# Eight slots of 4-bit-weight codes take the first layer's ring places, and eight loads move from the third stage to the last

**Profiler page.** One profiled execution on the slowest core, in us unless ns is written; L12 is line 12 of the kernel. 1 busy time (PEld: TensorE's weight loads), 2 busy tenths in 40 slices (PEclk: granted clock), 3 DMA queues, 4 the chain that ended last, 5 costly groups with the idle time before them and its releaser, 6 DMA issues.

```text
span 464.7 us, 9758 instructions; the slowest of 8 cores (456.7 to 464.7 us)
## 1 busy us (share of the span) xinstructions
PE 375.9 (81%) x3832; PEld 327.3 (70%) x3832; DVE 335.0 (72%) x509; ACT 265.7 (57%) x793; POOL 193.9 (42%) x199
## 2 busy tenths in 40 slices
PE   3939798568779947998989989989988994349996
PEld 2918787566558747897979888879978883337565
DVE  2787717576986689989889777667787775353895
ACT  1526633445467403866786887877877771253471
POOL 0453002176767422296395555546533100400552
PEclk9867889788888989999999999999999998576999
DMA  7999960223999999999999999999999879990001
GB/s 194 329 340 307 347 239 1 76 92 23 77 84 85 85 87 156 117 87 87 86 89 86 87 89 92 144 83 85 89 87 87 78 242 305 337 305 0 2 0 45
DMA packets 20577, 60.80 MB, mean 131 GB/s; under 512 B 5538, under 2 KB 6050, under 8 KB 20020
## 3 DMA queue, kind: packets, MB, share of 16 engines
q0 software_dynamic: 5760, 20.97, 53.6%
q1 hardware_dynamic: 11394, 37.08, 24.3%
q10 hardware_dynamic: 3378, 2.14, 1.9%
HBM read 122.57 MB, written 0.52 MB: 265 GB/s over the span
## 4 chain that ended last, share of the span: by engine, by line
PE 31%; DVE 14%; ACT 8%; DMA 7%; issue 2%; POOL 2%; DVEq 0%; ACTq 0%; POOLq 0%
PE g_bank L1725 10%; PE g_bank L1726 9%; DMA early<-in_f_router 7%; DVE g_bank L1502 5%; ACT g_bank L1633 4%; ACT g_E L1667 2%; PE g_bank L1780 2%; DVE WL L299 1%; PE f_bank L319 1%; PE g_bank L1798 1%; DVE g_low_INV L1484 1%; PE f_bank L321 1%; PE f_bank L320 1%; PE g_bank L1744 1%; PE g_bank L1791 1%
## 5 line engine op out<-in xcount | busy, mean ns | idle before, releaser
L1633 ACT ACTIVATE g_bank<-g_bank,tables_ST 128x128 f32<-128x128 f32 x292 | 80.4, 361 | 31.5 <-PE g_bank L1726 31.0
L299 POOL TENSOR_TENSOR WL<-ring,WH 128x512 fp32r<-128x512 f32 x49 | 66.7, 1373 | 75.7 <-ACT WH L290 75.5
L1725 PE MATMUL g_bank<-g_low_XH,ring 128*128 128x128 f16 x768 | 91.9, 219 | 7.1 <-DVE g_bank L1502 2.8
L1726 PE MATMUL g_bank<-g_low_XL,ring 128*128 128x128 f16 x768 | 91.7, 219 | 0.0
L1502 DVE TENSOR_TENSOR g_bank<-g_bank,tables_ST 128x512 f32<-128x512 f32 x117 | 76.4, 692 | 18.3 <-PE g_bank L1726 17.4
L290 ACT ACTIVATE WH<-ring 128x512 fp32r<-128x512 f32 x105 | 62.6, 627 | 42.0 <-PEq L173 14.8
L1725 PEld LDWEIGHTS g_bank<-g_low_XH,ring 128*128 128x128 fp8e4 x768 | 74.4, 98 | 11.8 <-DVE g_bank L1502 4.8
L299 DVE TENSOR_TENSOR WL<-ring,WH 128x512 fp32r<-128x512 f32 x56 | 59.7, 1098 | 23.9 <-ACT WH L290 23.7
L1726 PEld LDWEIGHTS g_bank<-g_low_XL,ring 128*128 128x128 fp8e4 x768 | 75.1, 98 | 1.1 <-issue 1.0
L1725 PE MATMUL g_bank<-g_CH,ring 128*128 128x128 f16 x512 | 62.9, 219 | 6.1 <-ACT g_bank L1633 4.6
L1502 DVE TENSOR_TENSOR g_bank<-g_bank,tables_STO 128x512 f32<-128x512 f32 x79 | 52.9, 694 | 19.4 <-PE g_bank L1726 18.9
(11 more groups left out here) (348 smaller groups left out, 790.7 us busy)
## 6 DMA issues: line engine op xcount, KB each, us to landing
ring<-in_g_stream POOLq DMA_DIRECT2D x40, 512.0 KB, 88.3
ring<-in_m_stream SPq DMA_DIRECT2D x26, 512.0 KB, 19.3
ring<-in_f_stream SPq DMA_DIRECT2D x24, 512.0 KB, 18.5
ring<-in_a_stream SPq DMA_DIRECT2D x8, 512.0 KB, 15.8
residual<-in_x SPq DMA_DIRECT2D x4, 256.0 KB, 6.9
early<-in_a_read SPq DMA_DIRECT2D x1, 1024.0 KB, 10.7
early<-in_m_read SPq DMA_DIRECT2D x1, 1024.0 KB, 4.9
early<-in_g_scale_rows SPq DMA_DIRECT2D x1, 1024.0 KB, 14.3
```

The lines of the kernel that those rows point to most:

```text
L299: eng.tensor_tensor(self.WL[n % PART_SLOTS][:, :], self.tile(name, t), f32(self.WH[n % PART_SLOTS][:, :]), ALU.subtract).then_inc(self.lo_ ...
L1633: last = act.activation(dst[:, j, :], src[:, j, :], ACT.Copy, scale=ratio(c, k)[:, j:j + 1])
L1725: pe.matmul(bank[:, cols], codes[:, cols], high[:, k, :], start=k == 0 and j == 0, stop=False, skip_group_check=True)
L1726: mm = pe.matmul(bank[:, cols], codes[:, cols], low_part[:, k, :], start=False, stop=True, skip_group_check=True)
```

**Starting point.**

- time, median of 3 runs: 467.38 us (466.22 to 467.69)
- profiled execution: 466.48 us; span of its slowest core 464.7 us (cores 456.7 to 464.7)
- busy, share of the span: PE 81%, PEld 70%, DVE 72%, ACT 57%, POOL 42%
- software DMA queue (codes): 20.97 MB, 53.6% of the 16 engines' span
- hardware DMA queue of SyncE: 37.08 MB, 24.3%
- chain that ended last: PE 31%, DVE 14%, ACT 8%, DMA 7% (nearly all of it the router's load)

**Task.**

```python
x = x + xattn(layernorm(x), ...)   # layer 1: read, 16-head attention, write; layer 2: read, silu MLP, write
x = x + gqa(layernorm(x), ...)     # 32 heads, 8 kv heads, weights are 4-bit codes with scales per 128 rows
x = x + ffn(layernorm(x), ...)     # base_w product + top-2-of-16 router over rank-64 experts

# gqa
w = (qw.astype(float32) - 8) * repeat(scales, 128, axis=0)      # q, k, v, o
# ffn
base_out = einsum('bsi,oi->bso', x, base_w) + base_b
res_hidden = einsum('bsi,ri->bsr', x, A)                        # A and router_w: "the router's load"
probs = softmax(einsum('bsi,ei->bse', x, router_w))
... top 2, renormalised, combine ...
delta = einsum('bse,bsr,eor->bso', combine, res_hidden, B)
return base_out + delta * 0.5
```

**Modification.** The order of the ring becomes an explicit list. Eight code slots take the places of the first layer's eight groups, which the second layer's groups 16 to 23 had; the second layer's last ten groups (16 to 25) then follow in places that its own first groups leave. GpSimd issues these eight code loads at the head of stage `m`, six more from tile 40 of it, and the others in stage `g` (before: 21 within `m` from tile 11, three at its end, 16 in `g`). SyncE leaves the last eight of the 24 float loads of the last layer to stage `f`. The scale rows of the output product go to the place of XH, after the last q product, instead of into `early`; `early` is thus free sooner, and the router's load is issued at tile ENDED[7] + 12 of `g` instead of after the last zero-point products. The splitting of scale rows moves to later tiles.

```diff
--- before.py
+++ after.py
@@ -85,6 +85,8 @@
 PART_CODES = CODE_TILES // CODE_LOADS * NT
 CODE_SLOTS = G_TILES // CODE_TILES
 TABLES = 5 * 16
+F_LEFT = 8
+CODES_IN_M = 14
 
 
 def gqa_tables(arena):
@@ -188,15 +190,15 @@
         self.used = nc.alloc_semaphore(name="tile_used")
         self.codes_used = nc.alloc_semaphore(name="codes_used")
 
-        self.low_of, self.freed, self.first_group, self.first_float, self.is_codes = [], [], {}, {}, []
+        self.low_of, self.first_float = [], {}
         codes, lows = 0, {False: 0, True: 0}
+        freed = {}
         for name, (dram, tiles, is_codes) in streams.items():
-            self.first_group[name], self.first_float[name] = len(self.freed), len(self.low_of)
+            self.first_float[name] = len(self.low_of)
             for g in range(tiles // (CODE_TILES if is_codes else GROUP)):
-                self.is_codes.append(is_codes)
                 if is_codes:
                     codes += CODE_TILES
-                    self.freed.append([(self.codes_used, codes)])
+                    freed[name, g] = [(self.codes_used, codes)]
                 else:
                     for t in range(g * GROUP, (g + 1) * GROUP):
                         if self.direct(name, t):
@@ -205,7 +207,15 @@
                         by_pool = self.by_pool(name, t)
                         lows[by_pool] += 1
                         self.low_of.append((self.lo_done[by_pool], lows[by_pool]))
-                    self.freed.append(self.low_of[-GROUP:])
+                    freed[name, g] = self.low_of[-GROUP:]
+        groups = {name: sum(x == name for x, _ in freed) for name in streams}
+        split = RING - groups["a"]
+        self.order = [("a", g) for g in range(groups["a"])] + [("m", g) for g in range(split)]
+        self.order += [("g", g) for g in range(groups["a"])] + [("m", g) for g in range(split, groups["m"])]
+        self.order += [("g", g) for g in range(groups["a"], groups["g"])] + [("f", g) for g in range(groups["f"])]
+        self.place = {x: q for q, x in enumerate(self.order)}
+        self.freed = [freed[x] for x in self.order]
+        self.is_codes = [name == "g" for name, _ in self.order]
         self.issued = 0
 
     def direct(self, name, t):
@@ -233,26 +243,23 @@
             for sem, count in self.freed[q - RING]:
                 eng.wait_ge(sem, count)
 
-    def load(self, eng, name):
-
-        names = list(self.streams)
-        at = names.index(name) + 1
-        end = self.first_group[names[at]] if at < len(names) else len(self.freed)
-        until = min(end + RING, len(self.freed))
+    def load(self, eng, name, left=0):
+
+        end = max(q for x, q in self.place.items() if x[0] == name) + 1
+        until = min(end + RING, len(self.order)) - left
         for q in range(self.issued, until):
             if self.is_codes[q]:
                 continue
             self.wait_free(eng, q)
-            owner = [n for n in names if self.first_group[n] <= q][-1]
-            dram, _, _ = self.streams[owner]
+            owner, g = self.order[q]
             if owner == "f":
                 self.wait_codes(eng, G_TILES - 1)
-            eng.dma_start(self.raw[q % RING][:, :, :], dram[q - self.first_group[owner], :, :, :]).then_inc(self.loaded[q % RING], 16)
+            eng.dma_start(self.raw[q % RING][:, :, :], self.streams[owner][0][g, :, :, :]).then_inc(self.loaded[q % RING], 16)
         self.issued = until
 
     def load_codes(self, eng, j):
 
-        q = self.first_group["g"] + j
+        q = self.place["g", j]
         dram, _, _ = self.streams["g"]
         self.wait_free(eng, q)
         for h in range(CODE_LOADS):
@@ -263,20 +270,20 @@
         return self.raw[q % RING][:, :, :].rearrange("p g n -> p (g n)").bitcast(dt)
 
     def wait_loaded(self, eng, name, t):
-        q = self.first_group[name] + t // GROUP
+        q = self.place[name, t // GROUP]
         eng.wait_ge(self.loaded[q % RING], 16 * self.uses(q))
 
     def wait_codes(self, eng, t):
-        q = self.first_group["g"] + t // CODE_TILES
+        q = self.place["g", t // CODE_TILES]
         eng.wait_ge(self.codes_loaded[q % RING][t % CODE_TILES * NT // PART_CODES], 16 * self.uses(q))
 
     def tile(self, name, t):
-        return self.raw[(self.first_group[name] + t // GROUP) % RING][:, t % GROUP, :]
+        return self.raw[self.place[name, t // GROUP] % RING][:, t % GROUP, :]
 
     def codes(self, t):
 
         at = t % CODE_TILES * NT
-        return self.code_bytes(self.first_group["g"] + t // CODE_TILES, F8)[:, at:at + NT]
+        return self.code_bytes(self.place["g", t // CODE_TILES], F8)[:, at:at + NT]
 
     def high(self, eng, name, t):
         n = self.first_float[name] + t
@@ -995,20 +1002,20 @@
 
         @block.gpsimd
         def _(pool):
+            for j in range(A_TILES // GROUP):
+                st.load_codes(pool, j)
             for n in range(4):
                 st.low(pool, "m", n)
             read.pool(pool)
-            codes = 0
+            codes = A_TILES // GROUP
             for n in range(4, M_TILES):
                 st.low(pool, "m", n)
-                if 2 * codes + 5 <= n - 6:
+                if codes < CODES_IN_M and n >= 40 and n % 2:
                     st.load_codes(pool, codes)
                     codes += 1
                 if JOIN_AT <= n < JOIN_AT + C * JOIN_EVERY and (n - JOIN_AT) % JOIN_EVERY == 0:
                     cols = slice((n - JOIN_AT) // JOIN_EVERY * FEAT, ((n - JOIN_AT) // JOIN_EVERY + 1) * FEAT)
                     pool.tensor_tensor(R[:, cols], R[:, cols], H[:, cols], ALU.add).then_inc(joined, 1)
-            for j in range(codes, RING):
-                st.load_codes(pool, j)
             pool.wait_ge(joined, C)
             write.pool(pool)
 
@@ -1190,14 +1197,14 @@
         ROWS_EARLY = EARLY_BYTES // (4 * P)
         SN = [ar.shared("SN0", env["early"], EARLY_BYTES), ar.sb("SN1", [P, N_QKV * 2 - ROWS_EARLY, P])]
         SNR = [ar.over(f"SN{n}", f"SNR{n}", [P, SN[n].shape[1], P], F32R) for n in range(2)]
-        SNO = ar.over("SN0", "SNO", [P, O_CHAINS, NT])
-        SNOR = ar.over("SN0", "SNOR", [P, O_CHAINS, NT], F32R)
         high_rows = ar.sb("high_rows", [P, 8, P], F32R)
         xn = env["H"]
         norm = Norm(s, ar, R, xn, env["row_stats"])
         low = Arena(nc, "g_low_", env["parts_at"], env["after_parts"])
         XH = low.sb("XH", [P, KD, P], F16)
         XL = low.sb("XL", [P, KD, P], F16)
+        SNO = low.over("XH", "SNO", [P, O_CHAINS, NT])
+        SNOR = low.over("XH", "SNOR", [P, O_CHAINS, NT], F32R)
         ST, STO, rt, mask, sel = env["tables"]
         INV = low.sb("INV", [P, N_QKV, KD, 4])
         INVO = low.sb("INVO", [P, 4 * O_CHAINS, NH])
@@ -1368,10 +1375,10 @@
         Q_RATIOS, O_RATIOS = 12, 50
         QKV_STEPS = 3 + 2 + -(-(N_QKV - FIRST_SETS) // 2)
         RATIO_STEPS = QKV_STEPS + 2 + 4
-        SPLIT_ROWS = (9, 44, 56)
+        SPLIT_ROWS, SPLIT_LATE = (9, 40), (119, 123, 130)
         AT_SCORES = (118, 148, 166, 184, 202, 222, 242, 262)
         SCORES, MAX, EXP, INVERT, NORMALISE, TURN, COPY, VALUES, HIGH, LOW = 0, 1, 4, 8, 10, 18, 20, 23, 25, 28
-        LOAD_O_ROWS = ENDED[7] + 12
+        LOAD_O_ROWS, ROUTER = ENDED[N_QKV - 1] + 3, ENDED[7] + 12
 
         def step(i, k):
 
@@ -1379,9 +1386,8 @@
 
         SUM = [step(i + 1, 14) for i in range(NKV - 1)] + [step(NKV - 1, 32)]
         SUM_ADD = [at + 3 for at in SUM]
-        SPLIT_O = [step(i, 14) for i in range(3, NKV)] + [step(NKV - 1, 20)]
+        SPLIT_O = [step(NKV - 1, at) for at in (-8, -4, 0, 14, 18, 22)]
         SUMS_SCALED, ZERO_O = SUM_ADD[-1] + 2, SUM_ADD[-1] + 8
-        ROUTER = ZERO_O + 10
 
         bc = lambda ap: ap.unsqueeze(1).broadcast_to([ap.shape[0], REP, P])
         flat = lambda ap: ap.rearrange("p a n -> p (a n)")
@@ -1390,7 +1396,7 @@
         def _(sp):
             sp.dma_start(SN[0][:, :, :], t["g_scale_rows"][:, 0:ROWS_EARLY, :]).then_inc(rows_loaded, 16)
             sp.dma_start(SN[1][:, :, :], t["g_scale_rows"][:, ROWS_EARLY:, :]).then_inc(rows_loaded, 16)
-            st.load(sp, "g")
+            st.load(sp, "g", F_LEFT)
 
         @block.gpsimd
         def _(pool):
@@ -1462,8 +1468,12 @@
             ratios(0, slice(0, FIRST_SETS))
             pool.tensor_copy(ident16[:, :], ident[:, :]).then_inc(mask_set, 1)
             pool.tensor_copy(mask16[:, :], mask[:, :]).then_inc(mask_set, 1)
-            items = [(CODE_TILES * (j - RING + 1), lambda j=j: st.load_codes(pool, j)) for j in range(RING, CODE_SLOTS)]
-            items += [(SPLIT_ROWS[n], lambda n=n: split_rows(n)) for n in range(3)]
+            early = A_TILES // GROUP
+            items = [(CODE_TILES * (j - CODES_IN_M + 1), lambda j=j: st.load_codes(pool, j)) for j in range(CODES_IN_M, CODES_IN_M + early)]
+            items += [(46 + 4 * (j - CODES_IN_M - early), lambda j=j: st.load_codes(pool, j)) for j in range(CODES_IN_M + early, RING + early)]
```

(15 more changed lines are left out.)

**Estimate beforehand.** Where the change acts, the kernel was taken to be bound by hand-overs, not arithmetic. The sum was 467.4 - 8.8 - 5.1 - 1 + 4.5 = 457 us, in 449 to 468 us, with a 0.76 chance of faster.

**Effect.** Run time went up by 2.0%.

The changed kernel took 476.98 us (median of 4 runs) against 467.01 us of the kernel before on the same chip: 1.0201 times as long, with a 95% interval of 1.0158 to 1.0243. It is slower by about 10 us, where 10 us faster had been forecast.

A forecast was written before the change was run, and what follows sets the result against it.

The forecast's parts named there:

- The barrier: 8.8 us off: End of attention stage: SyncE, with eight float loads left over, gets free sooner; VectorE's 9.8 us idle shrinks, minus 8.8 us.
- The router in place early: 5.1 us off: Last stage: the router's weights lie in place long before, so ScalarE's 5.1 us stand for them goes, minus 5.1 us.
- 1 us from the clock: Slices around the last stage's start: the granted clock, at 5 to 8 tenths, may recover a little earlier, minus 1 us.
- The second layer: 4.5 us on: Second layer: constants and ten weight groups run beside earlier code loads at about 70 GB/s; late landings, plus 4.5 us.
- its strongest case against: Second layer: engines shared packet by packet, groups land 20 us late, about 472 us; any slower result had chance 0.17.
- The attention stage: "no change": Attention stage: it keeps its work and gets its codes earlier, so its time does not change.

The follow-up runs named there:

- The last part of the change alone: Kernel before plus only eight float loads left to the last stage, scale rows at XH's place, early router's load, late splits: 476.7 us, 1.019 times the kernel before.

**Why the prediction failed, and what the change costs.**

**Main cause.** Beside code loads the hardware queues advance one packet for each code packet, whatever its size (229 to 229 in 10 us, with 0.07 MB to 0.82 MB), and the change put two things that are paid in packets ahead of something urgent. In the second layer, the constants and, behind them, ten weight groups now run beside eight code loads: plus 11.5 us. In the attention stage the router's load, 640 KB in pieces of 320 bytes, took 79.3 us beside the codes, and the scale rows of the output product, issued behind it on ScalarE's queue, landed 39.4 us after their issue; GpSimd stood 22.8 us for them with the last head's normalisation behind it. That cost 11 us: with nothing changed but the router's load issued behind the scale rows, the rows landed in 14.3 us, the attention stage went from 233.9 to 222.9 us, and the kernel from 1.020 times the kernel before to 1.001 times (464.0 to 471.3 us over ten runs). With the ring order taken back as well, it took 0.955 times the kernel before, 450 us in its two fastest runs.

The forecast was 457 us. Stage by stage, the wait at the last barrier fell by 8.8 us (8.8 forecast) and the last layer by 7.0 us (6.1 forecast), while the second layer grew by 11.5 us (4.5 forecast) and the rest of the attention stage by 14.0 us (nothing forecast). Together that is 9.7 us, against 9.9 us by which the median span grew.

**The barrier: 8.8 us off. Right as to the wait.** SyncE was to leave eight float loads to the last layer and so release the stage sooner. VectorE's wait at the boundary fell from 9.8 to 1.0 us. But in the changed kernel nothing hung on it any more: on the slowest core the last code slot landed at 378.3 us, all 24 loads would by the 28.7 us that they took before have been issued by 407 us (an estimate), and the last layer began at 420.8 us, since the stage's own work ended so late. With the new ring order alone, all 24 loads still in place, the wait was 1.0 us too. The fewer loads pay where the work is not late: with router's load and ring order both put right the attention stage took 220.7 us, 8.0 us less than before.

**The router in place early: 5.1 us off, and 1 us from the clock. Right in sign for the router; the clock's part does not show.** No wait for the router's load is left at the split; the last layer went from 62.2 to 55.2 us, 7.0 us in all. TensorE's granted clock over that layer rose from a median of 0.88 to 0.91, but the length does not follow it: in the changed kernel the layer took 55.2 to 55.4 us on all eight cores, at clocks from 0.90 to 0.97, and in the kernel before a core at 0.91 took 61.7 us. What gave the 2 us beyond the router's wait was not traced.

**The second layer: 4.5 us on. The step that failed first.** The prediction took 70 GB/s from a load of 1 MB and one of 0.5 MB that ran beside the codes, and carried it over to all loads by bytes. Both of those have long rows, 8 KB and 4 KB, so that bytes and packets could hardly be told apart. The constants at the head of the second layer are 0.86 MB and by bytes 12 us; by packets they were some 35 us (they landed 7.0 us apart in the mean), with the one of 6 KB landing at 133 us, 40.9 us after its issue. The first of the ten groups landed at 141.3 us, wanted at 127.7 us, and the waits for the groups added up to 21.3 us on the slowest core. The layer grew by less, 11.5 us, since some of that time it had stood before as well, for its own products. After the hole, with TensorE busy 6.9 us of the 15 us from 127 us on, the granted clock was low: a mean of 0.50, the lower of its two levels (1.2 GHz), from 142 to 160 us, where the kernel before had 0.99. The prediction had named just this mechanism as its strongest case against, with 472 us. That its 472 us lies nearer to the measured 477 us than the sum does is partly luck: it counted some 20 us for a layer that lost 11.5 us, and had nothing for the attention stage. With 11.5 us in place of 4.5 us the prediction's own sum gives 464 us.

The Trainium skill, "DMA: Bandwidth & Descriptors", section "Queues, rings and completion order", says that each DMA engine goes round-robin between the queues with work, "at *packet* granularity". The counts of 229 packets to 229, with 0.82 MB to 0.07 MB, agree.

That the codes beside them were what held the groups up is shown: with the eight code loads moved behind, no wait for a group was left and the layer took 82.7 us. How much of the 11.5 us is the constants' alone is not isolated. With them issued behind the ten groups, ScalarE's first wait for a group was 1.5 us instead of 13.6 us; but the next six code loads then started at 141.7 us instead of 158.6 us, beside the remaining groups, and the layer took 107.9 us. Nor was issuing the eight code loads later a way out: the last code slot then landed at 389 us on core 0 (371 us in the changed kernel), TensorE waited 14.7 us for codes there, and the kernel took 490.5 us.

**The attention stage: "no change". The step that failed second, and the larger one: 14.0 us.** The prediction looked at the codes, which it rightly took to be there in time, and at the router's load as something that would "lie in place long before". It did not ask what stands behind that load on ScalarE's queue, how long 2048 pieces of 320 bytes take beside codes, or what GpSimd has behind the split. The trace of the kernel before had the hint: the router's 640 KB took 32.6 us there, 1 MB of scale rows only 15.5 us. The last part of the change alone, with ring and codes as before, took 476.7 us, as slow as the whole change, and its attention stage 247.2 us. So this hold-up needs nothing of the new ring order, and it decides the outcome: taking the ring order back leaves the time where it is, since the end of the hold-up follows the end of the codes (on all eight cores of both kernels the router's load landed 0.1 to 1.5 us after the last code slot); taking the hold-up away gives 12 us, and only then is the ring order's 11.7 us to be had too.

The same page and section of the Trainium skill states that on an engine the descriptors of a ring are consumed in order, SyncE and ScalarE having one row of rings each. The trace agrees: router's load issued at 299.4 us and landed at 378.7 us, scale rows issued at 341.8 us and landed at 381.2 us, 2.5 us behind it.

**What stays open.** Of the 14.0 us of the attention stage, 11.0 us went away with the router's load behind the scale rows; 3.0 us stayed with the new ring order, and 0.8 us without it. Where the 3.0 us come from was not traced. Nor do the 11.0 us add up from the waits: TensorE's longest wait for the late normalisation was 12.0 us on the slowest core and 3.6 to 10.1 us on the others. Part of the rest may be ScalarE's: issuing the scale rows with the router's load ahead in the queue took 5.0 us, 2.65 us of them idle, where it took 0.37 us with the router's load behind. The lower clock behind the hole (0.79 to 0.82) may be another part; these were not measured apart.

**What to carry to other kernels.**

Where a software queue keeps the DMA engines busy for hundreds of microseconds, cost every other load beside it in packets: 229 in 10 us here with rows of 48 or 320 bytes, 0.7 us of each of the 16 engines for each row, and still 185 in 10 us, 0.9 us for each, with rows of 4 KB. Look for loads of many short rows (the router's 2048 pieces of 320 bytes), and either run them where the queue is idle or behind all that is urgent on the same queue.

When a load is moved earlier, list what is issued behind it on its queue and what its waiting engine has behind the wait in its program; the 5 us won at the one end cost 11 us at the other here. And gains at a barrier are not additive with delays ahead of it: read which of the two ends last after the change.

**What was not expected of the hardware.**

A DMA issue on a hardware queue that still held a load of many short pieces took 5.0 us (4.7 to 6.7 us over the eight cores, up to 8.2 us with the last part of the change alone) instead of 0.37 us, and the compute engine that issued it stood idle for 2.65 us of them.

Two queues with 0.82 MB and 0.07 MB in the same 10 us moved exactly 229 packets each. The engine share of the code packets was 95% in that stretch and the other queue's 4.5%: nearly all the time of the small packets is waiting for the turn. With the codes idle, SyncE's queue moved 881 packets, 3.22 MB, in 10 us, so that a pause of the codes of one such stretch was worth as much as an estimated 48 us beside them (at 185 packets of that size in 10 us); the changed kernel got such a pause by its own stall, and the kernel with the constants moved behind lost it and took 107.9 us for the second layer.
